# Attention steps written out for every engine, and a ring of PSUM banks without dummy places

**Profiler page.** One profiled execution on the slowest core, in us unless ns is written; L12 is line 12 of the kernel. 1 busy time (PEld: TensorE's weight loads), 2 busy tenths in 40 slices (PEclk: granted clock), 3 DMA queues, 4 the chain that ended last, 5 costly groups with the idle time before them and its releaser, 6 DMA issues.

```text
span 932.0 us, 18707 instructions
## 1 busy us (share of the span) xinstructions
PE 763.8 (82%) x6121; PEld 449.9 (48%) x6122; DVE 610.0 (65%) x1347; ACT 426.8 (46%) x575; POOL 140.7 (15%) x133
## 2 busy tenths in 40 slices
PE   2666966588999999989999989999797725999940
PEld 1642842345545555545445545555454523666630
DVE  4667667487888888877888868888423461333326
ACT  2110112503666666665666646666635312555523
POOL 5103312200000000000000000000032353232342
PEclk9988977755999999999999989999967757999985
DMA  4012203502146221122112211200000011111133
GB/s 135 1 45 75 105 0 107 174 36 47 30 90 115 50 48 31 24 50 49 34 20 47 50 37 23 42 3 3 2 21 9 18 43 50 40 42 42 40 106 92
DMA packets 26302, 46.06 MB, mean 49 GB/s; under 512 B 5664, under 2 KB 19024, under 8 KB 24176
## 3 DMA queue, kind: packets, MB, share of 16 engines
q1 hardware_dynamic: 23792, 39.48, 18.6%
q0 software_dynamic: 2176, 4.48, 1.5%
q10 hardware_dynamic: 256, 1.05, 0.3%
HBM read 28.59 MB, written 15.49 MB: 47 GB/s over the span
## 4 chain that ended last, share of the span: by engine, by line
PE 67%; DVE 12%; issue 9%; ACT 4%; POOL 2%; ACTq 2%; DMA 2%; SPq 1%; DVEq 0%; POOLq 0%
PE ps L772 14%; PE ps L824 13%; PE ps L797 7%; PE ps L988 7%; PE ps L640 6%; PE ps L782 5%; DVE mx L1372 5%; PE ps L1006 4%; PE ps L804 3%; PE ps L714 2%; DVE mxb L1372 2%; POOL h_sorted L1651 2%; PE ps L874 1%; ACTq L498 1%; DVE hc L1330 1%
## 5 line engine op out<-in xcount | busy, mean ns | idle before, releaser
L1134 ACT ACTIVATE pT<-ps 128x1024 f32<-128x1024 f32 (+1 forms) x320 | 283.4, 939 | 188.1 <-PE ps L804 129.3
L1372 DVE TENSOR_REDUCE mx<-ps 128x1 f32<-128x512 f32 (+2 forms) x448 | 266.1, 647 | 70.5 <-PE ps L782 47.1
L772 PE MATMUL ps<-ks,qs 64*128 64x512 f32 (+3 forms) x768 | 210.0, 447 | 28.3 <-issue 11.5
L772 PEld LDWEIGHTS ps<-ks,qs 64*128 64x128 f32 x768 | 102.7, 198 | 168.7 <-DVE mx L1372 98.1
L824 PE MATMUL ps<-pT,vs 128*32 128x512 f32 (+3 forms) x1536 | 163.3, 514 | 0.1
L797 PE MATMUL ps<-qs,ks 64*128 64x512 f32 (+3 forms) x768 | 131.4, 396 | 4.3 <-ACT pT L1134 4.3
L1372 DVE TENSOR_REDUCE mxb<-ps 128x2 f32<-128x256 f32 (+2 forms) x192 | 106.8, 598 | 18.0 <-PE ps L782 11.8
L782 PE MATMUL ps<-mask_q,half_b 64*128 64x128 bf16 (+1 forms) x768 | 90.1, 255 | 0.0
L797 PEld LDWEIGHTS ps<-qs,ks 64*128 64x128 f32 x768 | 71.9, 193 | 20.5 <-issue 10.0
L1627 POOL COPY vs<-v_all 128x288 f32 (+1 forms) x16 | 7.2, 455 | 453.3 <-PE ps L824 453.2
L988 PE MATMUL ps<-w_exp,hT_t 128*128 x144 | 69.5, 606 | 1.5 <-ACT hT_t L1171 1.5
(11 more groups left out here) (189 smaller groups left out, 803.1 us busy)
## 6 DMA issues: line engine op xcount, KB each, us to landing
qs<-q_parts SPq DMA_DIRECT2D x60, 128.0 KB
ks<-k_parts SPq DMA_DIRECT2D x120, 64.0 KB
q_parts<-part SPq DMA_DIRECT2D x8, 512.0 KB
k_parts<-part SPq DMA_DIRECT2D x8, 512.0 KB
h_row<-h_sorted SPq DMA_DIRECT2D x36, 64.5 KB, 1.8
xt<-in_L_attn_x_dram SPq DMA_DIRECT2D x4, 512.0 KB, 4.5
w_exp<-in_L_ffn_expert_wv_dram SPq DMA_DIRECT2D x4, 512.0 KB, 9.9
yg<-y_rows SPq DMA_DIRECT2D x4, 512.0 KB, 4.1
```

The lines of the kernel that those rows point to most:

```text
L772: last = mm(ps[:, ring_bank(2 * k + r), a * nk:(a + 1) * nk], qs[g][rows(h, KZ), h // 2, t * P:(t + 1) * P], ks[g][rows(h, KZ), h // 2, k0 ...
L1134: A(pT[k % 4][:, 0:w].rearrange("p (r q) -> p r q", r=2), ps[:, pair:pair + 2, 0:w // 2], ACT.Exp, scale=SCALE).then_inc(s_ex, 1)
L1372: V.tensor_reduce(to[:, heads[0] % 2, at:at + m, col], ps[:, ring_bank(idx), 0:m * nk].rearrange("p (h k) -> p h k", h=m), AX_X, ALU.max). ...
```

**Starting point.**

| what | before |
| --- | --- |
| time, median of 3 | 933.49 us |
| profiled execution: time, span | 933.82 us, 932.0 us |
| mean granted TensorE clock | 0.886 |
| TensorE busy | 763.8 us (82%) |
| VectorE busy | 610.0 us (65%) |
| ScalarE busy | 426.8 us (46%) |
| GpSimd busy | 140.7 us (15%) |
| chain that ended last | TensorE 67%, VectorE 12%, issue 9%, ScalarE 4% |

**Task.**

```python
x = layernorm(x + ssm(x))                       # per channel 16 decaying states, plus D_vec * x
# --- _L0_ffn_ref ---
h = causal_depthwise_conv3(layernorm(x, ln1_w, ln1_b))
q, k, v = split(h @ attn_w, 3)                  # 16 heads of 8 channels, q and k turned by rope
scores = where(causal, q @ k.T / sqrt(8), -1e30)
y = x + (softmax(scores) @ v) @ proj_w
h = layernorm(y, ln2_w, ln2_b)
e = argmax(h @ router_w)                        # 4 experts, 512 hidden channels each
y = y + (silu(h @ wg[e]) * (h @ wv[e])) @ expert_proj[e]
out = layernorm(x + y)
```

**Modification.** The twelve looped steps are written out on TensorE, ScalarE, VectorE, GpSimd and the queue engine (SyncE), like the four ahead of them, so that every count and address is a constant. The ring is one list over all 16 steps with the real places alone: a place's bank now depends on the step, and `take_bank` waits for the place three before in that list.

```diff
-        RING = []
         TURNS = NEU // 2
         AT_MAX, AT_OUT0, AT_OUT1 = 1, 2, 7
-        for i in range(TURNS):
-            RING += [4 * i, 4 * i + 1, 4 * i + 2, 4 * i + 3]
-            RING += {AT_MAX: [MAXIMA], AT_OUT0: [OUT_0], AT_OUT1: [OUT_1]}.get(i, [])
-        RING += [None] * (-len(RING) % 3)
...
-        def ring_bank(what):
-            return 5 + RING.index(what) % 3
+        PLACES = []
+        for n in range(4 * NB):
+            for i in range(TURNS):
+                PLACES += [(n, 4 * i + c) for c in range(4)]
+                if i == AT_MAX and n > 0:
+                    PLACES.append((n, MAXIMA))
+                if i == AT_OUT0 and n > 1:
+                    PLACES.append((n, OUT_0))
+                if i == AT_OUT1 and n > 1:
+                    PLACES.append((n, OUT_1))
+        PLACE = {p: i for i, p in enumerate(PLACES)}
+        AFTER_0, AFTER_1 = 4 * AT_OUT0 + 3, 4 * AT_OUT1 + 3
+
+        def ring_bank(n, what):
+            return 5 + PLACE[n, what] % 3
...
             def take_bank(n, what):
-                at, m = RING.index(what) - 3, n
...
+                at = PLACE[n, what] - 3
+                if at < 0:
+                    return
+                m, before = PLACES[at]
+                if before == MAXIMA:
+                    pe.wait_ge(s_mn, m)
+                elif before == OUT_0:
+                    pe.wait_ge(s_on, 2 * (m - 2) + 1)
+                elif before == OUT_1:
+                    pe.wait_ge(s_on, 2 * (m - 2) + 2)
+                else:
+                    pe.wait_ge(s_mr, NMU * m + before + 1 + MR_CREDIT)
...
-            step(1, 0, 1, tail=False)
-            step(2, 0, 2)
-            step(3, 0, 3)
-            with pe.Fori(1, NB) as b:
-                for g in range(HG):
-                    step(4 * b + g, b, g)
+            for n in range(1, 4 * NB):
+                step(n, n // HG, n % HG, tail=(n > 1))
...
-            step(1, tail=False)
-            step(2)
-            step(3)
-            with act.Fori(1, NB) as b:
-                for g in range(HG):
-                    step(4 * b + g)
+            for n in range(1, 4 * NB):
+                step(n, tail=(n > 1))
...
-            with dve.Fori(1, NB) as b:
-                chain.base, chain.n = base + B_CHAIN * (b - 1), 0
-                for g in range(HG):
-                    step(4 * b + g, g, b - 1 if g < 2 else b)
-                assert chain.n == B_CHAIN, chain.n
-            chain.base, chain.n = base + B_CHAIN * (NB - 1), 0
+            for n in range(4 * NB):
+                step(n, n % HG, (n - 2) // HG, tail=(n > 1))
...
-            with pool.Fori(1, NB) as b:
-                for g in range(HG):
-                    n = 4 * b + g
+            for n in range(4 * NB):
+                if n > 1:
                     pool.wait_ge(s_pv, NEU * (n - 1) + PV_CREDIT)
-                    values(n, b, g)
+                values(n, n // HG, n % HG)
```

More of the change, by code:

```diff
@@ L458, in layer_kernel @@
         MAXIMA, OUT_0, OUT_1 = "maxima", "out 0", "out 1"
-        RING = []
         TURNS = NEU // 2
         AT_MAX, AT_OUT0, AT_OUT1 = 1, 2, 7
-        for i in range(TURNS):
-            RING += [4 * i, 4 * i + 1, 4 * i + 2, 4 * i + 3]
-            RING += {AT_MAX: [MAXIMA], AT_OUT0: [OUT_0], AT_OUT1: [OUT_1]}.get(i, [])
-        RING += [None] * (-len(RING) % 3)
-        assert len(RING) % 3 == 0
-        AFTER_0, AFTER_1 = RING[RING.index(OUT_0) - 1], RING[RING.index(OUT_1) - 1]
-        def ring_bank(what):
-            return 5 + RING.index(what) % 3
+        PLACES = []
[12 more added lines that the diff above has]
+            return 5 + PLACE[n, what] % 3
         AT_O = (0, 5, 15, 30)
@@ L573, in _ @@
             load_experts((2, 3))
-            with sp.Fori(1, NB - 1) as b:
-                for g in range(HG):
-                    max_rows(4 * b + g - 1, (g + 3) % 4)
-                    sp.wait_ge(s_es, NEU * (4 * b + g - 1))
-                    stage(sp, b + 1 if g >= 2 else b, (g + 2) % 4)
-            for g in range(HG):
-                n = 4 * (NB - 1) + g
-                max_rows(n - 1, (g + 3) % 4)
-                if g < 2:
+            for n in range(HG, 4 * NB):
+                max_rows(n - 1, (n - 1) % HG)
+                if n + 2 < 4 * NB:
                     sp.wait_ge(s_es, NEU * (n - 1))
-                    stage(sp, NB - 1, g + 2)
+                    stage(sp, (n + 2) // HG, (n + 2) % HG)
             max_rows(4 * NB - 1, 3)
@@ L771, in max_pair @@
                         h = MAXU[2 * k + r][3][a]
-                        last = mm(ps[:, ring_bank(2 * k + r), a * nk:(a + 1) * nk],
+                        last = mm(ps[:, ring_bank(n, 2 * k + r), a * nk:(a + 1) * nk],
                                   qs[g][rows(h, KZ), h // 2, t * P:(t + 1) * P],
@@ L780, in max_pair @@
                         for r in range(2):
-                            o = ps[:, ring_bank(2 * k + r), 0:m * nk].rearrange("p (h k) -> p h k", h=m)[:, :, nk - P:nk]
+                            o = ps[:, ring_bank(n, 2 * k + r), 0:m * nk].rearrange("p (h k) -> p h k", h=m)[:, :, nk - P:nk]
                             last = mm(o, half_b[rows(r, 64), c, :],
@@ L923, in step @@
                             pe.wait_ge(s_on, 2 * (n - 2))
-                        turn_max(hi, (g + 1) % 2, ring_bank(MAXIMA) if maxima else 5)
+                        turn_max(hi, (g + 1) % 2, ring_bank(n, MAXIMA) if maxima else 5)
                     if i == AT_OUT0 and tail:
@@ L931, in step @@
                             pe.wait_ge(s_on, 2 * lo)
-                        turn_out(lo, 0, ring_bank(OUT_0) if maxima else 5)
+                        turn_out(lo, 0, ring_bank(n, OUT_0) if maxima else 5)
                     if i == AT_OUT1 and tail:
@@ L937, in step @@
                             pe.wait_ge(s_on, 2 * lo + 1)
-                        turn_out(lo, 1, ring_bank(OUT_1) if maxima else 5)
+                        turn_out(lo, 1, ring_bank(n, OUT_1) if maxima else 5)
                     for k in (2 * i - 2, 2 * i - 1):
@@ L1094, in _, with negate_max @@
                     last.then_inc(s_vc[u], 1)
-            def negate_max(n, first=False, bank=ring_bank(MAXIMA)):
+            def negate_max(n, bank, first=False):
                 act.wait_ge(s_mt, n + 1)
@@ L1145, in step @@
                     if k == 2 * AT_MAX + 1 and head:
-                        negate_max(n - 1, not tail, ring_bank(MAXIMA) if at is None else 5)
+                        negate_max(n - 1, ring_bank(n, MAXIMA) if at is None else 5, not tail)
                     if k == TAILU + 1 and tail:
@@ L1371, in reduce_unit @@
                 to, col = (mx[par], t) if chunk == 0 else (mxb[par], t - 4)
-                V.tensor_reduce(to[:, heads[0] % 2, at:at + m, col], ps[:, ring_bank(idx), 0:m * nk].rearrange("p (h k) -> p h k", h=m),
+                V.tensor_reduce(to[:, heads[0] % 2, at:at + m, col], ps[:, ring_bank(n, idx), 0:m * nk].rearrange("p (h k) -> p h k", h=m),
                                 AX_X, ALU.max).then_inc(s_mr, 1)
@@ L1398, in step @@
                     if idx == AFTER_0 and tail:
-                        normalise(n - 2, b, (g + 2) % 4, 0, ring_bank(OUT_0))
+                        normalise(n - 2, b, (g + 2) % 4, 0, ring_bank(n, OUT_0))
                     if idx == AFTER_1 and tail:
-                        normalise(n - 2, b, (g + 2) % 4, 1, ring_bank(OUT_1))
+                        normalise(n - 2, b, (g + 2) % 4, 1, ring_bank(n, OUT_1))
                 combine(n, g % 2)
[L1404 to L1409, removed]
-            with dve.Fori(1, NB) as b:
-                chain.base, chain.n = base + B_CHAIN * (b - 1), 0
-                for g in range(HG):
-                    step(4 * b + g, g, b - 1 if g < 2 else b)
-                assert chain.n == B_CHAIN, chain.n
-            chain.base, chain.n = base + B_CHAIN * (NB - 1), 0
+            for n in range(4 * NB):
+                step(n, n % HG, (n - 2) // HG, tail=(n > 1))
             def moments(u, signal):
```

**Forecast.** TensorE was taken to set the attention's pace, busy 39.49 of 40 us between 280 and 320 us. Gains of 10.2 + 2 + 5 = 17 us off 933.5 gave 916 us, range 908 to 925.

**Outcome.** The kernel now needs 1.3% less time.

The changed kernel takes 920.95 us (median of 4 runs, 917.41 to 923.62) against 932.17 us before (4 runs, 929.85 to 935.6; one more than in the table ahead of the change): a ratio of 0.9874, 95% interval 0.9826 to 0.9923, or 11.2 us less. The profiled execution has a span of 920.1 us against 932.0 us. The counts and the busy times of what the engines compute are the same; the instructions of the span, which include those not counted as busy, fall from 18707 to 16913, as counters, branches and address arithmetic are gone from the program. One execution of a later run, at a granted clock of 0.714, took 1004.24 us and is left out of that run's median and ratio.

The account below looks back on a forecast made before the run.

Parts of the forecast that it names:

- The jumps: Attention loop over batches: two jumps back at about 5.1 us each on TensorE; written out, 10.2 us should go.
- The low clock after a jump: TensorE after a jump back: clock low for some microseconds, counted within the about 5.1 us per jump.
- The ring: Step starts in the attention: without dummies TensorE no longer waits 0.34 us for the last reduction; about 15 places, 5 us.
- The small refill gain on VectorE: Attention without dummies: perhaps a little more than 5 us, since VectorE is refilled sooner; no size given.
- Register arithmetic counted as free: Waits in the looped steps: written-out steps ahead run as fast, so register arithmetic seems free; no gain counted.
- The end of the loop: Stretch from 640 to 680 us, clock 0.91, where the work changes anyway: 1 to 3 us counted.
- The sum: Whole kernel: 10.2 + 2 + 5 = 17 us of 933.5 to be won.
- Straight code stalling as the jump did: Longer code, 12 steps: 2.8 us each, 34 us lost against 17 won, 950 us; slower by over 1% 0.04.

**Why the prediction was right, and where its account was wrong.**

The forecast was 916 us, between 908 and 925; 920.95 us was measured, 11.2 us below before. The main cause is that the jumps back of the loop are gone, on TensorE and on VectorE together. Measured between the transposes of the maxima, of which each step has one at the same place, an ordinary step took 28.97 us before, and the two steps with a jump 33.99 and 34.74 us: an excess of 10.8 us. With TensorE and VectorE written out and all else as before, the excess is gone, the stretch from the first such transpose to the last shrinks from 450.71 to 440.63 us, by 10.1 us, and the kernel takes 919.72 us.

**The jumps, forecast 10.2 us: the size was right, the reason was half of it.** The size came from the distance of like instructions in two steps, which holds whatever happens in between. The reason given was the 2.78 us of issue that the chain shows on TensorE, and the low clock after it. The chain follows one engine at a time, and so it hid that VectorE jumps too. At the second jump VectorE's timeline has 3.19 us before its next reduction, with no wait that the profile shows, and TensorE waited 1.22 us for that reduction after its own 2.11 us. Written out alone, TensorE stood still 2.94 us later in the same step, waiting for VectorE, and 8.9 of the 10.8 us of excess stayed; the kernel took 931.34 us, no gain that can be measured. Written out alone, VectorE left 6.4 us of excess and 930.89 us. Only both together gave the gain. The parts (1.9 and 4.4 us) don't add up to the whole (10.8 us): the two stops lie side by side, TensorE's from 534.9 to 537.0 us and VectorE's from 535.8 to 539.0 us. That the half reason did no harm is luck: the change wrote out all five engines, and the same forecast for TensorE alone would have failed.

**The low clock after a jump: right.** From 411 to 428 us the granted clock averaged 0.80 before, 0.90 with either jump left, and 1.00 with all five engines written out; over two levels, full and half, that is 6.8, 3.4 and 0 us at the low one. Right after the jump eight products with the values took 1.93 us, and 1.07 us at the full clock. The Trainium skill (page "TensorE: Matmul & The Clock Gate", section "Loop structure matters more than you think") says that the loop nest decides whether matmuls keep the full clock, with matmuls that follow at once as the good case and a long wait for a DMA between them as the bad one. The trace agrees as to idle time, though the wait here is the loop's own jump: 2.11 us idle, then 1.22 us, and the next eight products ran at nearly half speed.

**The ring, forecast 15 places at 0.34 us, 5 us: right, a little large.** With all five engines written out, a step takes 29.07 us with the dummies and 28.74 us without them, 0.33 us each, and 4.3 us over the attention (440.35 against 436.08). TensorE's idle time at a step's start, 0.34 us before, is gone. The small refill gain on VectorE that was allowed for on top did not show. In the time of the whole kernel the ring's gain is not shown: with all five engines written out and the dummies kept it took 924.64 us, but with only TensorE and VectorE written out and the dummies kept the kernel took 919.72 us, no more than the full change.

**Register arithmetic counted as free: right.** With the same ring the written-out steps take 29.07 us and the looped ones 28.97.

**The end of the loop, forecast 1 to 3 us: wrong.** The interval over the loop's end, between the last two of these transposes, is 31.55 us before and 31.50 after. From 653 to 664.4 us, where the loop before ends, the clock was 1.00. The low clock of 640 to 680 us belongs to the next stage and is there after the change too (0.91 before, 0.74 after, when more of that stage lies in the window).

**The sum, 17 us against 11.2 measured: the step that failed is that all of the gain would reach the end.** The attention won 14.6 us in the trace: of the 17 us, the 2 us for the loop's end did not come, and the ring's term was 0.7 us too large. The profiled executions differ by 11.9 us. In that pair the head was 1.5 us shorter and the part behind the attention 4.3 us longer: 3.41 us in place of 1.91 for one set of router products, and 12.70 us in place of 10.38 to get the experts' products going, at a granted clock of 0.60 in place of 0.80. The 12.7 us do not hang on the ring: in eight traces, of the kernel before, the changed one twice and five variants, they stand in six, three of these with the old ring. The part behind the attention takes 267.7 to 273.1 us in the eight, the three longest with the new ring. What decides this was not settled, nor was it seen ahead.

**Straight code stalling as the jump did, the feared way to 950 us: it did not happen.** The written-out steps run at one pace: the 13 intervals from the second transpose of maxima to the last but one take 28.73 to 28.75 us each. Nor did the code get three times as long: the eight steps in TensorE's and VectorE's code became sixteen. The instruction queues even moved less, 1.05 MB before and 0.89 MB after (queue and kind, packets, MB, share of 16 engines; before, then after):

```profile
q8 instruction: 50, 0.82, 0.4%
...
q14 instruction: 28, 0.23, 0.1%
```

```profile
q8 instruction: 44, 0.72, 0.3%
...
q14 instruction: 21, 0.17, 0.1%
```

The 50 packets of the first queue stand in the two traces in which TensorE has its loop, and 44 in the six in which it is written out. So the loop saved nothing there: its turns were brought in again, as straight code is.

**What to carry to other kernels.**

Price a loop by the distance of like instructions in two neighbouring iterations, across the jump and away from it; the "issue" entry in a chain is only part of it. When several engines run the same loop and feed each other through a few buffers, look at each one's timeline at the jump: writing out one engine may bring nothing, and writing out the two on the path may bring all: here that took 919.72 us, with the loops of the other three engines kept. A gain in one stage should be carried to the end only with an allowance for the stages behind it when their clock goes up and down.

**What the runs showed of the hardware that was not expected.**

A jump back over a loop of four steps cost TensorE 2.1 to 2.2 us of standstill and VectorE 3.2 us, each with nothing but issue seen. The Trainium skill (page "Advanced Engine Details and Errata", section "Control Flow Timing") gives a compare-and-branch as about 108 ns; the stops seen here are some twenty to thirty times that, so the branch as such is not what they consist of. What they do consist of, no run here took apart.

Written-out steps were not faster than looped ones: 29.07 us against 28.97 us with the same ring.
